# Softmax sums turned into 128x4 columns, inverted there and spread by TensorE, in an attention and grouped-projection kernel

**Profiler page.** The page is one execution under the profiler, slowest core; times in us unless marked ns, Lnnn a source line. Parts: engine busy times, 40 slices in busy tenths (PEclk is TensorE's granted clock), DMA queues, the critical chain, the costliest instruction groups (busy, mean ns, idle before and its releaser), DMA issues.

```text
span 2080.3 us, 31678 instructions
## 1 busy us (share of the span) xinstructions
PE 2036.2 (98%) x8896; PEld 1550.9 (75%) x8896; DVE 1831.6 (88%) x2399; ACT 1766.7 (85%) x2591; POOL 1682.9 (81%) x935
## 2 busy tenths in 40 slices
PE   8999999999999999999999999999999999999998
PEld 7877777777777777777777777777777777777774
DVE  3378999999899999999998899998999999999997
ACT  4477889888888888898888899888898899999995
POOL 3368889888879888889887789888898788888894
PEclk9999999999999999999999999999999999999999
DMA  5213443335663244442466433344444622221124
GB/s 187 102 50 112 161 136 120 113 120 172 210 198 108 83 153 152 160 131 103 136 210 214 165 116 107 119 151 164 158 156 153 197 71 71 71 71 62 45 75 142
DMA packets 136041, 271.60 MB, mean 131 GB/s; under 512 B 15280, under 2 KB 33712, under 8 KB 129584
## 3 DMA queue, kind: packets, MB, share of 16 engines
q1 hardware_dynamic: 135984, 270.86, 39.2%
HBM read 144.71 MB, written 134.48 MB: 134 GB/s over the span
## 4 chain that ended last, share of the span: by engine, by line
PE 48%; ACT 18%; DVE 12%; issue 11%; DMA 1%; POOL 1%; ACTq 1%; SPq 0%; DVEq 0%; POOLq 0%
PE s_ps L482 6%; PE s_ps L483 6%; PE s_ps L484 6%; PE pv_ps L541 5%; ACT p_ps L816 5%; PE pv_ps L484 4%; PE pv_ps L483 4%; PE pv_ps L482 4%; DVE sum_sb L1158 4%; DVE max_sb L1135 3%; ACT s_sb L790 3%; PE w_ps L484 2%; PE w_ps L482 2%; PE w_ps L483 2%; DVE even_lo L1150 2%
## 5 line engine op out<-in xcount | busy, mean ns | idle before, releaser
L1031 POOL TENSOR_TENSOR s_sb<-s_sb,max_all 128x1024 f32<-128x1024 f32 x465 | 1111.7, 2412 | 0.0
L1135 DVE TENSOR_TENSOR max_sb<-s_ps,max_sb 128x1024 f32<-128x1024 f32 x480 | 582.7, 1214 | 42.7 <-ACT s_sb L790 39.1
L790 ACT ACTIVATE s_sb<-s_ps 128x1024 f32<-128x1024 f32 x512 | 526.2, 1028 | 109.8 <-PE s_ps L484 62.9
L482 PE MATMUL s_ps<-q_hi,k_lo 128*128 128x512 f32 x1024 | 479.7, 468 | 16.2 <-DVE max_sb L1132 5.3
L1158 DVE TENSOR_TENSOR sum_sb<-p_ps,sum_sb 128x512 f32<-128x512 f32 x713 | 483.4, 678 | 0.0
L816 ACT ACTIVATE p_ps<-s_sb 128x512 f32<-128x512 f32 x744 | 423.8, 591 | 0.0
L484 PE MATMUL s_ps<-q_hi,k_hi 128*128 128x512 f32 x1024 | 403.2, 394 | 0.0
L483 PE MATMUL s_ps<-q_lo,k_hi 128*128 128x512 f32 x1024 | 402.9, 393 | 0.0
L1005 POOL TENSOR_TENSOR rsum_all<-odd_nat,rsum_all 128x512 f32<-128x512 f32 x217 | 283.2, 1305 | 136.1 <-ACT odd_nat L825 136.1
L1150 DVE TENSOR_TENSOR even_lo<-p_ps,even_hi 128x512 fp32r<-128x512 f32 x496 | 337.3, 680 | 23.7 <-ACT p_ps L816 23.7
L482 PEld LDWEIGHTS s_ps<-q_hi,k_lo 128*128 128x128 f32 x1024 | 192.9, 188 | 120.9 <-issue 40.7
(11 more groups left out here) (203 smaller groups left out, 3259.2 us busy)
## 6 DMA issues: line engine op xcount, KB each, us to landing
x_raw<-in_x_dram SPq DMA_DIRECT2D x96, 256.0 KB, 6.9
xs_hi_scratch<-xs_hi SPq DMA_DIRECT2D x24, 1024.0 KB, 4.4
xs_lo_scratch<-xs_lo SPq DMA_DIRECT2D x24, 1024.0 KB, 7.4
xs_hi<-xs_hi_scratch SPq DMA_DIRECT2D x92, 256.0 KB, 5.1
xs_lo<-xs_lo_scratch SPq DMA_DIRECT2D x92, 256.0 KB, 6.0
x_scratch<-in_x_dram SPq DMA_DIRECT2D x8, 1024.0 KB, 5.8
xs_hi<-x_scratch SPq DMA_DIRECT2D x32, 256.0 KB, 3.9
q_hi_scratch<-stage_hi SPq DMA_DIRECT2D x31, 256.0 KB, 2.9
```

Source lines behind the costliest of these rows:

```text
L482: pe.matmul(o, a_lo, b_hi, start=start, stop=False)
L790: act.activation(s_sb[:, p, :, :], s_ps[:, p % 2, :, :], ACT.Copy).then_inc(s_saved, 1)
L1031: pool.tensor_tensor(s_sb[:, p, :, :], s_sb[:, p, :, :], max_all[:, None, :].broadcast_to([P, 2, QC]), ALU.subtract)\
L1135: dve.tensor_tensor(max_sb[:, :, :], s_ps[:, p % 2, :, :], max_sb[:, :, :], ALU.max)\
```

**Old kernel.**

| what | value |
|---|---|
| time, median of 3 runs | 2081.6 us (2081.29 to 2082.07) |
| profiled execution, its own time | 2082.14 us, span 2080.3 us |
| mean granted TensorE clock | 0.996 |
| busy in the whole span: TensorE, VectorE, ScalarE, GpSimd | 2036.2, 1831.6, 1766.7, 1682.9 us |
| TensorE and VectorE busy in 1000 to 1100 us (periods with projections) | 99.53 and 91.69 us |
| TensorE and VectorE busy in 1800 to 1900 us (periods without them) | 96.44 and 94.56 us |
| TensorE's waits for VectorE, 1620 us to the end (7 periods without projections) | 5.3 us for the first running maximum, 3.6 for the reciprocal, 1.8 for the folded maximum, 1.2 for the low halves |
| last period: values on TensorE | until 2063.4 us, 0.43 us a pass |
| last period: wait of TensorE for the load of the last x | 2.9 us, until 2033.45 us |
| last period: sum of one 128x512 tile on VectorE | 0.75 us; the last one ends at 2063.24 us |
| last period: the two reciprocals of 128x256 | 1.76 us from 2067.27, 1.75 us from 2069.40 us |
| last period: first matmul of the last products, last one | 2071.90 us, 2076.24 us |

**Reference program.**

```python
def _L0_conv_ref(x, wq, bq, wk, bk, wv, bv, wo, bo):
    b, c, h, w = x.shape          # (4, 512, 64, 64) fp32
    n = h * w
    xf = x.reshape(b, c, n)
    q = jnp.einsum('oc,bcn->bon', wq, xf) + bq[:, None]    # 128 channels
    k = jnp.einsum('oc,bcn->bon', wk, xf) + bk[:, None]
    v = jnp.einsum('oc,bcn->bon', wv, xf) + bv[:, None]
    energy = jnp.einsum('bci,bcj->bij', q, k)
    attn = jax.nn.softmax(energy, axis=-1)
    out = jnp.einsum('bcj,bij->bci', v, attn)
    out = jnp.einsum('oc,bcn->bon', wo, out) + bo[:, None]
    return out.reshape(b, c, h, w) + x

def _L1_conv_ref(x, wc):          # wc: (4, 128, 128)
    B, C, H, W = x.shape
    xr = jnp.transpose(x, (0, 2, 3, 1)).reshape(B, H, W, 4, 128)
    out = jnp.einsum('bhwij,ijk->bhwik', xr, wc)
    out = out.reshape(B, H, W, C).transpose(0, 3, 1, 2)
    return jax.nn.gelu(x + out, approximate=False)

# reference: _L1_conv_ref(_L0_conv_ref(x, ...), wc)
```

**Patch.** In every period but the last the split of the sum and the two matmuls with ones are gone. Four fp32 matmuls, each with a 128x128 block of the sum as weights and the column of ones as data, give the sum as 128x4 (`sum_columns`); VectorE inverts that (`reciprocal_columns`), TensorE spreads it as it spreads the maximum (`reciprocal_broadcast`), and VectorE copies the result out of PSUM (`reciprocal_copy`). In the last period the sums are taken a pair of tiles at a time in two PSUM banks; the last x comes in two loads, and half of its products with M are made behind the values; the last products are made in one piece of 512 columns. The removed semaphores and the declarations of the new ones are left out here.

```diff
@@ -129,7 +130,9 @@
         y_ps = [w_ps[:, :], p_ps[:, 0, :], p_ps[:, 1, :], w_ps[:, :]]
         y2_ps = [s_ps[:, 1, 0, :], s_ps[:, 1, 1, :], s_ps[:, 1, 0, :], s_ps[:, 1, 1, :]]
         y_last_ps = [s_ps[:, 0, 0, :], s_ps[:, 0, 1, :], w_ps[:, :], p_ps[:, 1, :]]
-        sum_last_ps = p_ps[:, 0, :]
+        sumc_ps = s_ps[:, 0, 0, 0:PT]
+        sumc_last_ps = p_ps[:, 0, 0:PT]
+        rsum_last_ps = p_ps[:, 0, :]
         maxt_ps = s_ps[:, 0, 1, :].rearrange("p (k j) -> p k j", k=PT)
         sumb_ps = s_ps[:, 1, 0, :]
         maxb_ps = s_ps[:, 1, 1, :]
...
@@ -348,6 +347,13 @@
                         sp.wait_ge(xs_lo_done, xs_lo_count(g - 1, max(parts)))
                 for c in parts:
                     sp.dma_start(x_raw[:, c, :], x_part(n, c)).then_inc(xk_loaded[c], 16)
+
+            def load_x_last(i):
+
+                parts = slice(2 * i, 2 * i + 2)
+                for of, to in zip(xs_dram, (x_last_hi, x_last_lo)):
+                    sp.dma_start(to[:, parts, :].bitcast(fp32), of[G - 1][:, parts, :])\
+                      .then_inc(x_last_loaded[i], 16)
 
             def store(m, c, of):
                 sp.wait_ge(y_saved, START + CT * m + c + 1)
...
@@ -391,12 +397,13 @@
                 if g == G - 2:
                     sp.wait_ge(s_ready, PAIRS * G)
                     for k in range(CHUNKS // 2):
+                        if k == 1:
+                            load_x_last(0)
                         sp.dma_start(v_raw[k], vn_dram[G - CHUNKS + k]).then_inc(v_loaded[k], 16)
-                    for of, to in zip(xs_dram, (x_last_hi, x_last_lo)):
-                        sp.dma_start(to.bitcast(fp32), of[G - 1]).then_inc(x_last_loaded, 16)
                 if g == G - 1:
                     for k in range(CHUNKS // 2, CHUNKS):
                         sp.dma_start(v_raw[k], vn_dram[G - CHUNKS + k]).then_inc(v_loaded[k], 16)
+                    load_x_last(1)
                 y_of = y_buf if g < G - CHUNKS else y_buf_tail
                 if g < G - CHUNKS - 1:
                     load_xk(g + 1, range(XS_EDGE, CT))
...
@@ -568,10 +575,26 @@
                 pe.wait_ge(maxcol_done, m + 1)
                 broadcast_column(maxb_ps, max_col).then_inc(maxb_ready, 1)
 
-            def sum_broadcast(g, to=sumb_ps):
-                pe.wait_ge(total_lo_done, g + 1)
-                pe.matmul(to, ones_r[:, :], sum_lo, start=True, stop=False)
-                pe.matmul(to, ones_r[:, :], sum_hi, start=False, stop=True).then_inc(sumb_ready, 1)
+            def sum_columns(g):
+
+                pe.wait_ge(total_done, g + 1)
+                pe.wait_ge(max_done, PAIRS * (g + 1) + LAST)
+                for k in range(PT):
+                    mm = pe.matmul(sumc_ps[:, k:k + 1], sum_sb[:, k * P:(k + 1) * P], ones[:, :],
+                                   start=True, stop=True)
+                mm.then_inc(sumc_ready, 1)
+
+            def last_sum_columns():
+                pe.wait_ge(sum_last_done, PAIRS)
+                for k in range(PT):
+                    for h in range(2):
+                        mm = pe.matmul(sumc_last_ps[:, k:k + 1], max_sb[:, h, k * P:(k + 1) * P], ones[:, :],
+                                       start=(h == 0), stop=(h == 1))
+                mm.then_inc(sumc_ready, 1)
+
+            def reciprocal_broadcast(g, to):
+                pe.wait_ge(rcol_done, g + 1 - COLUMNS_FROM)
+                broadcast_column(to, rsum_col).then_inc(sumb_ready, 1)
 
             def last_image_edge(g):
 
...
                 layer2(3, False, y_ps[3])
                 max_broadcast(g + 1)
-                sum_broadcast(g)
+                reciprocal_broadcast(g, sumb_ps)
                 values(LAST, g)
 
             def period(g, first=False, ahead=True, project=True, new_k=None, new_v=None, raw=False,
...
@@ -654,6 +678,7 @@
                     pe.wait_ge(xy_loaded[1], 16 * g if raw else xy_count(g - 1))
                     pe.wait_ge(sums_done, TILES * (g + 1))
                     layer2(1, raw, y_ps[1])
+                sum_columns(g)
                 if ahead:
                     max_transpose(g + 1)
                 if y:
@@ -674,9 +699,9 @@
                               x_last_hi[:, c, :], start=True, stop=False)
 
             def last_period(g):
-                pe.wait_ge(x_last_loaded, 32)
+                pe.wait_ge(x_last_loaded[0], 32)
                 pe.wait_ge(y_saved, START + CT * (g - 1))
-                for c in range(CT):
+                for c in range(2):
                     layer2_x(g, c)
                 pe.wait_ge(a_done, g)
                 for p in range(PAIRS):
@@ -696,18 +721,17 @@
                     if c >= 2:
                         pe.wait_ge(y_saved, START + CT * (g - 1) + c - 1)
                     layer2(c, False, y2_ps[c])
+                    if c == 0:
+                        last_sum_columns()
                     if c == 1:
-                        sum_broadcast(g, sum_last_ps)
-                for i, half in enumerate(HALVES):
-                    if i == 0:
-                        pe.wait_ge(a_lo_first, 1)
-                    else:
-                        pe.wait_ge(a_lo_done, g + 1)
-                    for c in range(CT):
-                        mm = split_product(y_last_ps[c][:, half], woM_lo[:, c, :], woM_hi[:, c, :], a_lo[:, half],
-                                           a_hi[:, half], start=False, stop=bool(i))
-                        if i:
-                            mm.then_inc(y_ready, 1)
+                        reciprocal_broadcast(g, rsum_last_ps)
+                        pe.wait_ge(x_last_loaded[1], 32)
+                        layer2_x(g, 2)
+                        layer2_x(g, 3)
+                pe.wait_ge(a_lo_done, g + 1)
+                for c in range(CT):
+                    split_product(y_last_ps[c], woM_lo[:, c, :], woM_hi[:, c, :], a_last_lo, a_last_hi,
+                                  start=False, stop=True).then_inc(y_ready, 1)
 
             for n in range(CHUNKS):
                 if n:
...
@@ -921,6 +945,9 @@
                     split_a(g - 1)
                 for c in range(CT):
                     layer2(c, g - 1, y_buf_tail[c], y2_ps[c], True)
+                    if c == 1:
+                        act.wait_ge(a_done, g + 1)
+                        act.activation(a_last_hi, rsum_all[:, :], ACT.Copy).then_inc(a_hi_done, 1)
 
             act.wait_ge(consts_ready, 1)
             act.activation(warm[:, :], ones[:, :], ACT.Exp)
...
@@ -964,9 +991,6 @@
             with act.Fori(G - CHUNKS, G - 1) as g:
                 period(g, project=False)
             last_period(G - 1)
-            for i, half in enumerate(HALVES):
-                act.wait_ge(a_half, i + 1)
-                act.activation(a_hi[:, half], rsum_all[:, half], ACT.Copy).then_inc(a_hi_half, 1)
             for c in range(CT):
                 layer2(c, G - 1, y_last[:, c, :], y_last_ps[c])
 
...
@@ -1057,9 +1081,6 @@
             with pool.Fori(G - CHUNKS, G - 1) as g:
                 period(g, project=False)
             last_period(G - 1)
-            pool.wait_ge(a_hi_half, 1)
-            pool.tensor_tensor(a_lo[:, HALVES[0]], rsum_all[:, HALVES[0]], a_hi[:, HALVES[0]].bitcast(fp32),
-                               ALU.subtract).then_inc(a_lo_first, 1)
 
         @block.vector
         def _(dve):
...
@@ -1158,24 +1179,18 @@
                     dve.tensor_tensor(sum_sb[:, :], p_ps[:, i % 2, :], sum_sb[:, :], ALU.add)\
                        .then_inc(sums_done, 1)
 
-            def sum_high(g):
-                dve.wait_ge(total_done, g + 1)
-                dve.wait_ge(pv_done, PAIRS * g + LAST)
-                dve.tensor_copy(sum_hi, sum_sb[:, :]).then_inc(total_hi_done, 1)
-
-            def sum_low(g):
-                dve.wait_ge(total_hi_done, g + 1)
-                dve.tensor_tensor(sum_lo, sum_sb[:, :], sum_hi.bitcast(fp32), ALU.subtract)\
-                   .then_inc(total_lo_done, 1)
-
             def split_edge(c, g):
                 dve.wait_ge(xs_hi_done, CT * (g + CHUNKS + 1) + c + 1)
                 dve.tensor_tensor(xs_lo[:, c, :], x_raw[:, c, :], xs_hi[:, c, :].bitcast(fp32),
                                   ALU.subtract).then_inc(xs_edge_lo, 1)
 
-            def reciprocal(g, of):
+            def reciprocal_columns(g, of):
+                dve.wait_ge(sumc_ready, g + 1 - COLUMNS_FROM)
+                dve.reciprocal(rsum_col[:, :], of).then_inc(rcol_done, 1)
+
+            def reciprocal_copy(g, of):
                 dve.wait_ge(sumb_ready, g + 1)
-                dve.reciprocal(rsum_all[:, :], of).then_inc(rsum_done, 1)
+                dve.tensor_copy(rsum_all[:, :], of).then_inc(rsum_done, 1)
 
             def normalise(g, first):
                 dve.wait_ge(rsum_done, g + 1)
...
@@ -1184,13 +1199,12 @@
 
             def sum_pair(p):
                 dve.wait_ge(exp_last_done, p + 2)
-                for h in range(2):
-                    if p + h == 0:
```

(50 more changed lines are left out.)

**Estimate beforehand.** TensorE was taken to bound the first 24 of 32 periods, with VectorE and TensorE closer to a tie in the seven late ones. 2081.6 + 21 - 1.5 - 3.5 = about 2097 us; predicted 2096 us, range 2081 to 2106.

**After the run.** Slower: a run takes 1.1% more time than it did.

The kernel after takes 2104.72 us (median of 4 runs, 2104.46 to 2105.88), the kernel before 2081.84 us on the same chips. The ratio is 1.011, with a 95% interval of 1.0097 to 1.0123: 22.9 us slower. The forecast was 2096 us, slower, within 2081 to 2106.

A forecast was written before the change was run, and what follows sets the result against it.

The forecast's parts named there:

- TensorE bounds the first 24 periods, and VectorE's saving is worth nothing there.: First 24 of 32 periods: TensorE busy 99.5 of 100 us; the 3.36 us reciprocal and splitting steps taken from VectorE delay nothing.
- The four sum matmuls cost 0.9 us, 0.3 us of it in a gap, the spread 0.27 us more: 0.9 us a period, +21 us.: First 24 periods: sum matmuls partly fill the gap before the transposes; spread 0.81 us replaces 0.54 us; +21 us.
- The other way that the forecast named, about 2070 us: New one-column matmuls hide in gaps, VectorE gives 1.5 us per late period, 6 us at the end; faster: chance 0.10.
- A rival: Experiment's rival, passes ahead of the maximum's path cost: moved behind, periods return to 62.7 to 63.0 us, 2079 to 2085 us.
- The seven periods without projections gain 0.2 us each, -1.5 us.: Seven late periods, near a VectorE-TensorE tie: TensorE waits 1.7 us for VectorE, takes 0.9 us new work; -1.5 us in all.
- The last period ends 3.5 us sooner.: Last period: values start about 2.5 us sooner, sums of pairs relieve VectorE, 2.8 us of layer 2 come late; gain 3.5 us.

**Why the prediction was right, and where one term was wrong.**

**The main cause.** In 24 of 32 periods TensorE has next to no spare time (busy in 99.5 of 100 us), and the change moves work from VectorE, which has spare time there (91.7 of 100 us), to TensorE: eight one-column passes for the sum (0.81 us), and a spread in eight passes in place of two matmuls with ones (0.44 us more). Some 0.3 us of it fills a gap. These 24 periods grew by 21.5 us of the 22.9 us. Leaving the four sum matmuls out of the changed kernel brought it from 2104.7 to 2089.9 us; four such matmuls put into the middle of each period of the old kernel, read by nobody, made it 2109.8 us.

**"TensorE bounds the first 24 periods, and VectorE's saving is worth nothing there."** Right. Giving VectorE the full 3.36 us reciprocal back in the changed kernel left those periods at 1533.3 us against 1533.6 us.

**"The four sum matmuls cost 0.9 us, 0.3 us of it in a gap, the spread 0.27 us more: 0.9 us a period, +21 us."** Right in kind and, with some luck, in sum; the parts differ. The sum matmuls hold TensorE for 0.81 us and make a common period 0.52 us longer, 13.1 us in the 24. With them left out, the spread and the rest still cost 0.42 us a common period and 8.4 us in the 24, where 0.27 us a period was forecast: the 0.54 us of the two old matmuls held the slow first step from an fp32 group to an fp32r matmul (0.31 us instead of 0.23), which is still paid, only one matmul later, and the spread of the maximum grew from 0.81 to 0.89 us, as fp32 passes follow it now. The gap exists where the last layer is three split matmuls; in the eight periods where it has a plain fp32 matmul, TensorE comes to the transposes only when the maximum is folded, there is nothing to fill, and most of them grew by 1.28 us. Fifteen periods at 0.94 us and eight at 1.28 us would make 24.3 us, an estimate; what brought it down to 21.5 us is that TensorE's waits for loads around the changes of image fell from 3.2 to 0.4 us, which the forecast did not have. A second trace of each kind agrees: 2.8 us with the old periods and only the last one changed, 0.6 us with the new ones and the wide reciprocal kept. So the sum met the forecast because two things that it left out nearly cancel, the missing gap in the eight periods and the shorter waits for loads.

The other way that the forecast named, about 2070 us, had the new passes hidden in gaps and a gain of 1.5 us in each late period and 6 us at the end. The passes put into mid-period did not hide (0.9 us a period), VectorE's saving was worth 0.3 us in a late period, and the end gained 3.0 us.

A rival had it that the place is what costs, ahead of the maximum's path. With the same passes behind the spread of the maximum and behind the last layer-2 product, those 24 periods grew by 28.3 us. The place matters the other way: ahead of the transposes the passes use a gap in which TensorE waited anyway.

The Trainium skill, "TensorE: Matmul & The Clock Gate", section "LDWEIGHTS (loading the stationary operand)", says that a weight load costs by the columns of the weights, not by the rows. By the formula in that section of the Trainium skill, a load of 128 columns is 0.107 us, an estimate. The traces fit that: each pass loads 128 columns of weights, and one with a single data column cost 0.10 to 0.11 us (0.81 us for eight in the kernel after, 0.91 us in mid-period), as much as one with 128 data columns (0.81 to 0.89 us for eight). No run here changed the rows or the columns of the weights.

**"The seven periods without projections gain 0.2 us each, -1.5 us."** This is the step that failed: they lost 0.5 us each, +3.8 us in all, 5.3 us from the forecast. The new work was sized right: by the starts of TensorE's matmuls at the end of such a period it is 0.9 us. To come to a gain of 0.2 us, 1.1 us had to be given back by waits, and that failed: the forecast set TensorE's waits for VectorE (1.7 us a period) against the new work as if the one could absorb the other. Only 0.3 us a period of them, the wait for the folded maximum, lie where the sum matmuls stand, and the 0.9 us are counted after that gap is filled. The others lie later, most of them at the second and third pair of scores, and they gave back 0.3 to 0.4 us.

The sum matmuls stand ahead of the transposes, on the chain from the maximum over ScalarE and GpSimd to the next exponentials. With them left out, the seven periods took 396.8 us, +0.9 us, so they make 2.8 of the 3.8 us, and the wider spread is mostly absorbed. With them and the spread moved behind the spread of the maximum, the last values between, the change cost 0.2 us a late period instead of 0.5. And the VectorE time that was saved is worth only 0.3 us a late period: with the 3.36 us reciprocal kept in the changed kernel, the seven took 401.8 us against 399.7. TensorE's waits for VectorE in the seven were 12.7 us before, 10.8 us with the reciprocal kept and 8.8 us in the changed kernel. They did not fall further, as a new wait of 5.4 us appeared, for a running maximum ahead of which VectorE itself waits for ScalarE's copy of the scores.

**"The last period ends 3.5 us sooner."** Right in direction, 0.5 us too much: 51.7 us became 48.8 us, and with the last period changed alone the kernel took 2079.2 us (ratio 0.9983, 0.9974 to 0.9993). The values were to start 2.5 us sooner, half of the load's wait and 1.4 us of layer 2; counted from the last copy of the maximum they started 4.1 us sooner (3.66 us behind it, 7.78 before), as TensorE's whole wait for the load, 2.9 us, was gone. But then they waited for exponentials and ended 2.7 us sooner. The steps behind the values were to bring 1 us more and brought 0.3 us (16.9 to 16.6 us): TensorE's wait of 1.9 us there is gone, but in its place TensorE has 1.7 us for the column of the sum, 0.8 us for the spread and 1.5 us of layer 2. The forecast wrote 2.8 us for this last part; only half of the products with M, 1.5 us, moved there (from 2092.14 to 2093.63 in the trace of the kernel after). Which part of the last period brings how much was not tried.

**The sum.** The terms as written make +16 us, the forecast was put at 2096 us, +14.4 us, and the two traces differ by +21.5 + 3.8 - 3.0 + 0.4 = +22.7 us. Of the 8.3 us between the 14.4 and the 22.7 us, 5.3 us are the late periods, 0.5 us each the end and the first 24 periods, 0.4 us the setup, and 1.6 us were lost between the terms and the number.

**What to carry to other kernels.**

Before work is moved to TensorE to make it cheaper elsewhere, count its passes by the time from start to start: an fp32 matmul with a single data column cost 0.20 to 0.23 us here, as much as an fp32r matmul with 512. Where TensorE has no spare time, each pass adds itself to the period at nearly any place, and what is saved on VectorE (4.45 us a period became 0.87) is worth nothing. Spare time counts only where it stands: in a late period the passes of the change cost 0.5 us ahead of the transposes of the maximum and 0.2 us behind its spread, and four matmuls more, ahead of scores in mid-period, cost 0.7 us.

**What the runs showed of the hardware that was not expected.**

Eight fp32 passes of 128 columns took 0.81 us from their start to that of the fp32r matmul behind them (1015.19 to 1016.00), and 0.89 us to that of further fp32 passes (1014.30 to 1015.19). The fp32r matmul behind such a group then holds its successor off for 0.32 us (1016.00 to 1016.32), where 0.23 us is the rule, so the group costs about 0.9 us either way. The eight passes with one data column took 0.81 us in a period with projections, ahead of the transposes and ahead of the values, 0.87 us ahead of the transposes in one without (2050.39 to 2051.26), and 0.91 to 0.92 us where they were added in mid-period; why these differ was not tried.

A reciprocal of 128x512 took 3.36 us on VectorE, a copy of the same 128x512 out of PSUM 0.69 us, a reciprocal of 128x4 0.18 us. The Trainium skill, "VectorE: DVE Perf Modes", section "First, the fixed hardware budget", says that the reciprocal is an iterative divide with a repeat count; the traces agree in that it took 4.9 times as long as the copy; the steps inside it are not shown.
